# The begin of the inverse half of a spectral layer: staging by column parts, four turn buffers, two pairs of height banks

### What is the reference?

```python
def _spectral_conv(h, w1, w2):
    xf = jnp.fft.rfft2(h)
    top = jnp.einsum('bixy,ioxy->boxy', xf[:, :, :M1, :M2], w1)
    bot = jnp.einsum('bixy,ioxy->boxy', xf[:, :, -M1:, :M2], w2)
    of = jnp.zeros(xf.shape, dtype=xf.dtype)
    of = of.at[:, :, :M1, :M2].set(top)
    of = of.at[:, :, -M1:, :M2].set(bot)
    return jnp.fft.irfft2(of, s=(h.shape[-2], h.shape[-1]))
...
for l in range(LAYERS):
    sc = _spectral_conv(h, w1r[l] + 1j * w1i[l], w2r[l] + 1j * w2i[l])
    pw = jnp.einsum('bihw,oi->bohw', h, pw_w[l]) + pw_b[l][None, :, None, None]
    y = sc + pw
    mean = y.mean(axis=(0, 2, 3), keepdims=True)
    var = y.var(axis=(0, 2, 3), keepdims=True)
    y = (y - mean) * jax.lax.rsqrt(var + EPS)
    y = y * gamma[l][None, :, None, None] + beta[l][None, :, None, None]
    h = jax.nn.gelu(y, approximate=False)
```

### What was edited?

At the begin of the inverse half of every layer: quads 0 and 1 are staged in two parts, the columns of mode blocks 0 to 6 (28 of 32) once the read of block 6 is done, and the last 4 once block 7 is read. The four turns of quad 0 go to four banks (`psT` and `psS`) and wait for no read among themselves. The height products of quad 0 alternate between two pairs of banks, `psS` and the two of `PS[3]`. Both staging copies of quad 2 follow the height reads of quad 0; they stood between them. For all quads: the first sum's wait for the last height read stands behind its pointwise products; it stood ahead of them.

```diff
--- before.py
+++ after.py
@@ -92,6 +92,8 @@
         psT = [PS[0][:, 0:512], PS[0][:, 512:1024]]
         psS = [PS[1][:, 0:512], PS[1][:, 512:1024]]
         psY = PS[2:4]
+        psT4 = psT + psS
+        psR = [psS, [PS[3][:, 0:512], PS[3][:, 512:1024]]]
         ps0 = PS[3]
         psH = PS[0:3]
         psF = [PS[3][:, 0:512], PS[3][:, 512:1024]]
@@ -436,36 +438,34 @@
                                                  XC[i][:, m, :, :].rearrange("p f b -> p (f b)"), start=True, stop=True)
                     last.then_inc(s_mx, 1)
 
-            def turn(L, q, i, g):
+            def turn(L, q, i, g, begin=False):
 
                 Q = L * NQ + q
                 if g == 0:
                     pe.wait_ge(s_yq, (Q + 1) * 2)
-                pe.wait_ge(s_t3e, Q * 4 + g + 1)
+                pe.wait_ge(s_t3e, Q * 4 + (2 if begin else g + 1))
                 for j in range(4):
                     at = ((g % 2) * 4 + j) * 256 + (g // 2) * 128
-                    last = pe.transpose(psT[g % 2][:, j * 128:j * 128 + 128], YQ[i][:, at:at + 128], ID[:, :])
+                    last = pe.transpose((psT4[g] if begin else psT[g % 2])[:, j * 128:j * 128 + 128], YQ[i][:, at:at + 128], ID[:, :])
                 last.then_inc(s_t3, 1)
 
-            def rows(L, q, i, n):
+            def rows(L, q, i, n, begin=False):
 
                 Q = L * NQ + q
                 if n == 0:
                     pe.wait_ge(s_t3e, T3E_CREDIT + (Q + 1) * 4)
-                pe.wait_ge(s_s3e, Q * 8 + 2 * n + 2)
+                pe.wait_ge(s_s3e, Q * 8 + (max(2, 2 * n) if begin else 2 * n + 2))
                 pe.nop().then_inc(s_go, 1)
                 for s in range(2):
                     for hh in range(2):
                         bp = s ^ hh
-                        last = pe.matmul(psS[s][64 * hh:64 * hh + 64, :], C3[64 * bp:64 * bp + 64, 64 * hh:64 * hh + 64],
+                        last = pe.matmul(psR[n % 2 if begin else 0][s][64 * hh:64 * hh + 64, :], C3[64 * bp:64 * bp + 64, 64 * hh:64 * hh + 64],
                                          T3[i][64 * bp:64 * bp + 64, n * 512:n * 512 + 512], start=True, stop=True)
                     last.then_inc(s_s3, 1)
 
             def sums(L, q, i, k):
 
                 Q = L * NQ + q
-                if k == 0:
-                    pe.wait_ge(s_s3e, S3E_CREDIT + (Q + 1) * 8)
                 pe.wait_ge(s_hc, HC_CREDIT + L * 128 + 64 + q * NK + k + 1)
                 pe.wait_ge(s_ye, Q * NK + k + 1)
                 pe.nop().then_inc(s_go, 1)
@@ -475,6 +475,9 @@
                         pe.matmul(psY[k % 2][64 * s:64 * s + 64, hh * 512:hh * 512 + 512],
                                   PW[64 * bp:64 * bp + 64, 64 * s:64 * s + 64],
                                   YC[64 * bp:64 * bp + 64, k % 4, hh * 512:hh * 512 + 512], start=True, stop=False)
+                if k == 0:
+                    pe.wait_ge(s_s3e, S3E_CREDIT + (Q + 1) * 8)
+                    pe.nop().then_inc(s_go, 1)
                 for r in range(4):
                     for hh in range(2):
                         at = hh * 512 + r * 128
@@ -488,7 +491,7 @@
                     if finish:
                         sums(L, q - 1, 1 - i, k)
                     if prepare and k in ROWS_AT:
-                        rows(L, q, i, ROWS_AT[k])
+                        rows(L, q, i, ROWS_AT[k], begin=not finish)
                     if ahead and k in TURN_AT:
                         turn(L, q + 1, 1 - i, TURN_AT[k])
 
@@ -512,7 +515,7 @@
                         modes(L, h * 2 + i, i, h)
                 pe.wait_ge(s_pwl, 64 * (L + 1))
                 for g in range(4):
-                    turn(L, 0, 0, g)
+                    turn(L, 0, 0, g, begin=True)
                 inverse(L, 0, 0, finish=False)
                 with pe.Fori(0, 3) as h:
                     inverse(L, h * 2 + 1, 1)
@@ -613,13 +616,13 @@
                 act.wait_ge(s_mx, MX_CREDIT + L * 16 + c * 2 + u + 1)
                 act.activation(XY[:, ds(c * 2048 + u * 1024, 1024)], PS[i * 2 + u][:, :], ACT.Copy).then_inc(s_mxe, 1)
 
-            def read_turned(L, q, i, g):
+            def read_turned(L, q, i, g, begin=False):
                 Q = L * NQ + q
                 act.wait_ge(s_t3, T3_CREDIT + Q * 4 + g + 1)
                 if g == 0:
                     act.wait_ge(s_s3, Q * 8 + 1)
                 t3 = T3[i].rearrange("p (o z kk) -> p o z kk", z=2, kk=16)[:, :, g // 2, (g % 2) * 8:(g % 2) * 8 + 8]
-                act.activation(t3, psT[g % 2].rearrange("p (kk o) -> p o kk", o=64), ACT.Copy).then_inc(s_t3e, 1)
+                act.activation(t3, (psT4[g] if begin else psT[g % 2]).rearrange("p (kk o) -> p o kk", o=64), ACT.Copy).then_inc(s_t3e, 1)
 
             def read_sum(L, q, k):
                 n = L * 64 + q * NK + k
@@ -686,7 +689,7 @@
                         read_modes(L, 6 + i, i, u)
                 act.wait_ge(s_prm, 32 * (L + 1))
                 for g in range(4):
-                    read_turned(L, 0, 0, g)
+                    read_turned(L, 0, 0, g, begin=True)
                 inverse(L, 0, 0, finish=False)
                 activate(L, 1, 0, 0)
                 with act.Fori(0, 3) as h:
@@ -782,6 +785,18 @@
             yv = XY[:, :].rearrange("p (kx kyp ri b) -> p kyp b kx ri", kx=KX, kyp=8, ri=2)
             yqv = [y.rearrange("p (kyp b kx ri) -> p kyp b kx ri", kyp=8, b=4, kx=KX) for y in YQ]
 
+            def stage_two(L):
+
+                for blocks, kxs in ((7, slice(0, 28)), (8, slice(28, 32))):
+                    dve.wait_ge(s_mxe, MXE_CREDIT + L * 16 + 2 * blocks)
+                    for q in range(2):
+                        if blocks == 7:
+                            dve.wait_ge(s_t3, (L * NQ + q) * 4 + 4)
+                        for ri in range(2):
+                            copied = dve.tensor_copy(yqv[q][:, :, :, kxs, ri], yv[:, :, q * 4:q * 4 + 4, kxs, ri])
+                            if blocks == 8:
+                                copied.then_inc(s_yq, 1)
+
             def stage(L, q, i, pieces=(0, 1)):
 
                 for ri in pieces:
@@ -790,14 +805,14 @@
                         dve.wait_ge(s_t3, (L * NQ + q) * 4 + 4)
                     dve.tensor_copy(yqv[i][:, :, :, :, ri], yv[:, :, ds(q * 4, 4), :, ri]).then_inc(s_yq, 1)
 
-            def read_rows(L, q, i, g):
+            def read_rows(L, q, i, g, begin=False):
                 Q = L * NQ + q
                 dve.wait_ge(s_s3, S3_CREDIT + Q * 8 + g + 1)
                 if g == 0:
                     dve.wait_ge(s_y, Q * 8 + 8)
                 m = (g % 2) * 64 + (g // 2) * 16
                 dve.transpose(S4[i].rearrange("p (r m) -> p m r", r=32)[:, m:m + 16, :],
-                              psS[g % 2].rearrange("p (m zk) -> p m zk", zk=32)).then_inc(s_s3e, 1)
+                              psR[g // 2 % 2 if begin else 0][g % 2].rearrange("p (m zk) -> p m zk", zk=32)).then_inc(s_s3e, 1)
 
             def stats(L, q, k):
                 n = L * 64 + q * NK + k
@@ -809,13 +824,15 @@
             def inverse(L, q, i, finish=True, prepare=True, following=True):
                 for k in range(NK):
                     if prepare and k in ROWS_AT:
-                        read_rows(L, q, i, ROWS_AT[k] * 2)
-                        read_rows(L, q, i, ROWS_AT[k] * 2 + 1)
+                        read_rows(L, q, i, ROWS_AT[k] * 2, begin=not finish)
+                        read_rows(L, q, i, ROWS_AT[k] * 2 + 1, begin=not finish)
                     if finish:
                         for late in ((k - 1, k) if k == 7 else () if k == 6 else (k,)):
                             stats(L, q - 1, late)
-                    if following and k in STAGE_AT:
+                    if following and finish and k in STAGE_AT:
                         stage(L, q + 2, i, (STAGE_AT[k],))
+                if not finish:
+                    stage(L, q + 2, i)
 
             def scale_shift(L):
                 base = L * SMALL
@@ -865,8 +882,7 @@
                 with dve.Fori(0, 4) as h:
                     for i in range(2):
                         forms(L, h * 2 + i, i)
-                stage(L, 0, 0)
-                stage(L, 1, 1)
+                stage_two(L)
                 inverse(L, 0, 0, finish=False)
                 with dve.Fori(0, 2) as h:
                     inverse(L, h * 2 + 1, 1)
```

### Where does the old version spend its time?

How to read it: one execution, slowest core, us unless ns; L and a number is a source line. 1 busy time by engine, 2 the same in 40 slices (tenths; PEclk the granted TensorE clock), 3 DMA queues, 4 the chain that set the end, 5 groups by cost and what they waited for, 6 DMA issues and landing times. The chain is left out here.

```text
span 2721.5 us, 84100 instructions
## 1 busy us (share of the span) xinstructions
PE 2079.8 (76%) x33032; PEld 1332.1 (49%) x33058; DVE 1800.3 (66%) x3215; ACT 1753.5 (64%) x1969; POOL 260.1 (10%) x180
## 2 busy tenths in 40 slices
PE   2555779938779966788984787997888497888886
PEld 0233655515555533574542565553222366777775
DVE  4444458868658868847867865883000378999998
ACT  2333444446568866656885655887998246888886
POOL 0000000000000000000000000000000203544444
PEclk9788899969889987899996889998999598999999
DMA  5444469987459987666997746997453100000001
GB/s 184 151 150 149 180 231 364 358 279 262 155 217 325 362 308 254 237 236 219 355 362 244 256 146 224 359 356 261 142 164 118 33 2 1 0 0 0 0 0 23
DMA packets 198269, 521.71 MB, mean 192 GB/s; under 512 B 43548, under 2 KB 46684, under 8 KB 189916
## 3 DMA queue, kind: packets, MB, share of 16 engines
q1 hardware_dynamic: 187868, 485.63, 51.3%
q10 hardware_dynamic: 9216, 33.56, 3.2%
q0 software_dynamic: 1024, 0.27, 0.1%
HBM read 347.13 MB, written 172.23 MB: 191 GB/s over the span
## 5 line engine op out<-in xcount | busy, mean ns | idle before, releaser
L587 ACT ACTIVATE y_in<-y_in,bn_scale_shift 128x1024 f32<-128x1024 f32 x448 | 548.7, 1235 | 154.8 <-DMA y_in<-y_scratch 142.9
L756 DVE STREAM_TRANSPOSE arena<-y_in 128x1024 f32<-128x1024 f32 x256 | 305.8, 1223 | 203.4 <-ACT y_in L579 139.6
L389 PE MATMUL ps<-arena,c_w_forward 32*32 32x512 f32 x4096 | 210.7, 843 | 255.7 <-DVE mode_weights L763 132.9
L629 ACT ACTIVATE row_modes<-ps,layer_params 128x1024 f32<-128x1024 f32 x256 | 284.6, 1112 | 184.9 <-PE ps L481 148.4
L481 PEld LDWEIGHTS ps<-c_w_inverse,arena 64*128 64x128 f32 x4096 | 251.3, 189 | 209.1 <-issue 209.1
L475 PE MATMUL ps<-y_in,pointwise_w 64*64 64x512 f32 x2048 | 276.2, 608 | 41.0 <-DVE arena L799 19.5
L799 DVE STREAM_TRANSPOSE arena<-ps 128x512 f32<-128x512 f32 x256 | 250.5, 1051 | 81.2 <-PE ps L460 80.2
L481 PE MATMUL ps<-c_w_inverse,arena 64*128 64x128 f32 x4096 | 300.7, 287 | 0.0
L805 DVE BATCH_NORM_STATS2 bn_stats<-row_modes 128x512 f32 (+1 forms) x256 | 171.4, 670 | 118.8 <-ACT row_modes L629 117.1
L1121 POOL TENSOR_TENSOR tokens_normed<-tokens_normed,ffn_bias 128x768 f32<-128x768 f32 x120 | 219.0, 1825 | 232.7 <-DVE tokens_normed L1647 232.7
L1304 PE MATMUL pm<-w_ffn_centered,message_t 128*64 128x130 f32 x2880 | 188.7, 281 | 58.1 <-ACT message_t L1418 56.9
(11 more groups left out here) (186 smaller groups left out, 3336.5 us busy)
## 6 DMA issues: line engine op xcount, KB each, us to landing
y_in<-y_scratch SPq DMA_DIRECT2D x512, 512.0 KB, 5.3
mode_weights<-in_modew SPq DMA_DIRECT2D x64, 1024.0 KB, 7.3
y_scratch<-row_modes SPq DMA_DIRECT2D x256, 256.0 KB, 4.5
y_scratch<-row_modes SPq DMA_DIRECT2D x512, 128.0 KB, 4.6
y_scratch<-y_in ACTq DMA_DIRECT2D x64, 512.0 KB, 3.7
mode_weights<-x_parts SPq DMA_DIRECT2D x96, 72.0 KB
x_parts<-modes SPq DMA_DIRECT2D x12, 192.0 KB, 2.6
modes<-in_x SPq DMA_DIRECT2D x4, 384.0 KB, 4.8
```

The lines of the kernel that those rows point to most:

```text
L389: last = pe.matmul(ps1[cb][32 * j:32 * j + 32, :], C1[row, wh, :], xts[i][row, j * 32:j * 32 + 32, wh, n * 16:n * 16 + 16], start=(wh == 0 ...
L587: act.activation(YC[:, k % 4, :], YC[:, k % 4, :], ACT.Gelu, bias=SS[:, 1:2], scale=SS[:, 0:1]).then_inc(s_hc, 1)
L629: act.activation(YO[k % 4], psY[k % 2][:, :], ACT.Identity, bias=PRM[:, 2:3]).then_inc(s_ye, 1)
L756: dve.transpose(XT[i][:, k * CH:k * CH + CH], YC[:, k % 4, :]).then_inc(s_xt, 1)
```

### How fast was the old version?

| what | value |
|---|---|
| median of 3 runs | 2723.85 us (2721.59 to 2727.73) |
| profiled execution, its own time | 2723.19 us |
| its span in the trace | 2721.5 us |
| TensorE (PE) busy | 2079.8 us, 76% |
| VectorE (DVE) busy | 1800.3 us, 66% |
| ScalarE (ACT) busy | 1753.5 us, 64% |
| DMA, mean over the span | 192 GB/s |
| granted TensorE clock, mean | 0.908 |

### What happened to the run time?

Change in run time: -1.7%.

| | before | after |
|---|---|---|
| median | 2723.27 us (2721.59 to 2727.73, 4 runs) | 2675.82 us (2674.55 to 2677.77, 4 runs) |
| ratio | | 0.9825, 95% interval 0.9812 to 0.9837 |
| span of the profiled execution | 2721.5 us | 2676.1 us |
| mean granted clock | 0.908 | 0.916 |

A forecast was written before the change was run, and what follows sets the result against it. A single chain of waits was taken to bound each layer's start: 2.1 + 0.4 + 4.8 - 1.0 = 6.3 us a layer, 25 over four, plus 5 in steady quads, 30 us less: 2694 us, range 2682 to 2708.

The forecast's parts named there:

- Staging by parts: Start of each layer's inverse half: of about 2.6 us of first-quad copies 0.5 stays on the path, 2.1 us saved.
- Four turn banks: Turns of the first quad in each layer: transposes run ahead of ScalarE, whose four reads remain; 0.4 us saved.
- The height stretch: First height product to first width product, each layer: eight reads back to back, 14.4 to about 9.6 us, 4.8 saved.
- The step that failed: Turns and first height product at each start: only 0.4 us saved on turns, about 1.6 us kept before the reads.
- The late copies of the third quad: Start of each layer: copies (2.6 us) follow the height reads; the third quad's first turn may wait about 1.0 us.
- The moved wait: Steady quads: about 11 us of TensorE waits for the last height read could be hidden; 5 us counted as gain.
- The rival: Inverse half: full DMA engines set the pace, load waits return, late copies stall starts 2 us; about 2731 us, slower 0.02.

### Why the direction was right and the gain was forecast too small

The kernel became faster by 47 us (2723.27 to 2675.82), against 30 forecast, because the start of the inverse half of each layer, from the last read of the mode products to the first width product, shrank from 21.9 to 12.3 us: 38.2 of the 45.4 us by which the profiled spans differ. That was the forecast's cause, at a smaller size. Taken out of the changed kernel one at a time, the early staging, the second pair of height banks and the moved wait cost 11, 17 and 18 us (2686.95, 2692.52 and 2693.98 us).

By the spans the forecast is short by 15.4 us: 9.0 in the starts (29.2 forecast), 3.7 in the first quad of sums of each layer, and 2.6 outside the inverse half, which can't be put down to the change. I estimate that 8.4 of the 15.4 are TensorE's clock, which the forecast had put at nothing: 5.7 in the starts (what the turns and the first height product gained beyond the 0.4 us forecast for them) and 2.7 in the first quads (the low clock cost 5.4 there before and 2.7 after). Most of the rest of the starts is the unbroken block of height reads.

- *Staging by parts saves 2.1 us a layer on the path.* Right: from the last mode read to the first turn it went from 2.78 to 0.67 us. With the staging alone put back whole, this piece was 2.78 us again.
- *Four turn banks save 0.4 us.* Right for the banks: with two banks and all else changed, the stretch from first turn to first height product was 0.36 us longer. But that stretch had shrunk by 1.43 us, from 4.49 to 3.06.
- *The height stretch, first height product to first width product, falls from 14.4 to 9.6 us in layer 0.* It fell to 8.5 (369.30 to 377.81). The reads became one block of 7.24 us, against 7.75 forecast from four pairs of 1.93; and the first height product handed over after 1.12 us and not 1.6. With one pair of banks alone put back the reads took 11.45 us in place of 7.29, so the second pair is the largest single piece, 4.16 us a layer.
- *The step that failed: the turns and the first height product were carried over at the durations of the profile before, as if they were theirs.* They were in part those of a halved clock. Before, TensorE stood still 3.7 us ahead of the turns, and the windows of layer 0 show a granted clock of 0.50 (1.2 GHz) in the first turns and 0.59 on to the first height product, which took 1.56 us; the second one, 3.7 us later in the same trace, took 1.09. By staging earlier the change cut that wait to 1.7 us, and the clock stayed at 1.00. Two runs separate the clock from the chain of waits. With the staging alone put back, the wait was 3.7 us again, the clock of layer 0 fell to 0.76 and 0.67 over turns and height product, and these took 1.2 us more a layer. With idle transposes added to the kernel before, whose results nothing reads and which shorten no wait for data, the turns and the first height product took 1.45 us less a layer, the start of a layer 1.49 and the first quads 5.4 us less in all, 11.4 us in four layers by the trace; the whole kernel took 0.9941 of the time before (0.9919 to 0.9963). Over all seven traces the rate was low in this stretch in each of the eight layers with a wait of 3.7 to 3.9 us ahead of the turns, and in none of the twenty with one of 1.4 to 1.7. The Trainium skill, in "TensorE: Matmul & The Clock Gate", section "What's actually happening", says that a monitor of how busy the array was gates its clock and that only half and full rate occur; the trace agrees, 0.50 and 1.00 in the windows that hold no change of rate.
- *The late copies of the third quad cost about 1.0 us a layer.* Right as a wait: TensorE waits 4.8 us for them in four layers. It does not show in the sum, since the first quad of sums, 24.7 us before on average, had also run part of its products at the low clock (23.3 with the idle transposes); after, only that of layer 0 does (0.54 over 6.5 us, 26.80 us against 24.10 in the other layers). So the first quads together went from 98.8 to 99.1 us, where 4 us more were forecast.
- *The moved wait gives 5 of 11 us in the steady quads.* The other seven quads took 5.0 us less in four layers; that it came out so exactly is luck, for these quads took 631.8 to 634.0 us in the four traces with the moved wait and 636.8 to 642.1 in the three without it. The mechanism is as forecast: an undisturbed quad went from about 23.35 to 22.83 us, with TensorE busy 46.00 of 46 us; in others the wait came back as a wait for a chunk (16.2 us before, 24.9 after), with the DMA engines full at 369 GB/s. With the wait alone put back, the second to fifth quad of each layer took 23.26 to 23.48 us, but that kernel was 18 us slower in all; by its trace 7.4 lay in the starts, where in three layers the longer wait of TensorE brought the low clock with it, 3.4 in the sums, and 4.9 outside the inverse half, which stay unexplained.
- *The rival, that the full DMA engines take the gain back*, did not come about. The DMA share is near 0 during the start, so there was little to collide with there; in the quads the waits for chunks did grow, but by 8.7 us only.

The second pair of banks works because the program lets no product be written to a bank that VectorE still reads: with one pair the next product waits for the read, and VectorE then waits for the product, 1.26 us between its pairs of reads; with two pairs it does not wait. The Trainium skill, in "PSUM — Partial Sum Buffer", section "PSUM bank collisions raise a hardware error", asks for such a guard by semaphores, by bank and 32-partition quadrant or, in its simple version, by bank; no run here leaves the guard out.

### What carries over to other kernels?

At a transition where nothing overlaps, follow the chain of waits piece by piece and ask of each row whether its duration belongs to the operation or to the clock it was granted: if the change shortens the wait ahead of it, take the duration from a stretch at full clock. A second set of PSUM banks turns an alternation of TensorE and a reader into the reader's own pace; it is worth mostly the idle time of the reader at each step, here 1.26 us ahead of three of the four pairs. A wait moved behind work that does not need it is worth its length only until the next limit, here the chunks that come in by DMA.

### What did the runs show of the hardware?

- Idle transposes that nothing reads, 20 ahead of the turns and 14 ahead of the sums, made the old kernel 15 us faster by the medians (2722.84 to 2707.78; 10 to 22 by the interval, 11.4 found in the trace at these two places): the low clock, and no wait for data, had cost this time.
- The clock also fell after two shorter waits: in layer 0 of the changed kernel the width product at 377.81 us still ran at full rate, TensorE having waited 1.55 us ahead of it, and after a further wait of 1.23 us the products from 380.19 us on ran at half rate (the pointwise products took 1.99 and not 1.09 us). In the other three layers the idle pieces there were 0.8, 0.5 and 1.2 us, and the rate stayed full.
- Height reads by VectorE in one unbroken block took 0.91 us each (7.24 us for eight), against 0.97 in blocks of two (1.93 us for two).
